# Step behind the last attention in an order of its own: output projection and second norm inside the MLP loop

**Trace summary.** The page is one execution under the profiler, slowest core; times in us unless marked ns, Lnnn a source line. Parts: engine busy times, 40 slices in busy tenths (PEclk is TensorE's granted clock), DMA queues, the critical chain, the costliest instruction groups (busy, mean ns, idle before and its releaser), DMA issues.

```text
span 2231.9 us, 63249 instructions
## 1 busy us (share of the span) xinstructions
PE 2147.7 (96%) x20080; PEld 1804.2 (81%) x20080; DVE 1693.3 (76%) x4340; ACT 1250.9 (56%) x2618; POOL 1042.9 (47%) x1300
## 2 busy tenths in 40 slices
PE   5899999999999999999999999999899999999998
PEld 3688888888888888888888888888778888787877
DVE  5677777777777677767877777778788888888873
ACT  1566666666655555556666666666554454545442
POOL 2345544454545445545554455445544434343433
PEclk7899999999999999999999999999999999999999
DMA  6422222222322221222232112212222111111210
GB/s 211 152 67 64 65 71 71 63 68 84 98 71 67 71 66 61 66 77 85 84 101 75 62 60 69 76 64 71 86 69 74 54 67 57 64 62 59 69 58 15
DMA packets 164911, 166.12 MB, mean 74 GB/s; under 512 B 29440, under 2 KB 144000, under 8 KB 164800
## 3 DMA queue, kind: packets, MB, share of 16 engines
q1 hardware_dynamic: 164800, 164.69, 22.8%
HBM read 58.47 MB, written 4.39 MB: 28 GB/s over the span
## 4 chain that ended last, share of the span: by engine, by line
PE 87%; DVE 7%; issue 3%; SPq 2%; DMA 1%; POOL 0%; ACT 0%; DVEq 0%; POOLq 0%; ACTq 0%
PE B L370 36%; PE B L528 15%; PE B L697 10%; PE B L674 7%; PE B L475 7%; PE B L537 4%; DVE NEGM L1017 3%; PE B L547 2%; PE B L631 2%; PE B L448 2%; SPq L1469 1%; DVE HF L1167 0%; SPq L240 0%; PE B L418 0%; DVE G L1024 0%
## 5 line engine op out<-in xcount | busy, mean ns | idle before, releaser
L878 ACT ACTIVATE PR<-B 128x512 f32<-128x512 f32 (+1 forms) x1024 | 505.0, 570 | 288.6 <-PE B L674 285.7
L1354 POOL TENSOR_TENSOR GHl<-G,GHh 128x256 fp32r<-128x256 f32 x512 | 377.4, 737 | 475.7 <-ACT GHh L852 288.5
L1017 DVE TENSOR_REDUCE NEGM<-B 128x2 f32<-128x512 f32 x768 | 484.6, 681 | 84.1 <-PE B L475 84.0
L370 PE MATMUL B<-H2h,W1h 128*128 128x256 f32 x1280 | 397.6, 311 | 3.1 <-issue 3.1
L370 PE MATMUL B<-H2h,W1l 128*128 128x256 f32 x1280 | 363.3, 284 | 0.0
L370 PE MATMUL B<-H2l,W1h 128*128 128x256 f32 x1280 | 362.6, 283 | 0.0
L852 ACT ACTIVATE G<-B,VEC 128x256 f32<-128x256 f32 x384 | 182.1, 474 | 285.1 <-PE B L370 285.1
L528 PE MATMUL B<-W2h,GHh 128*128 128x256 f32 x1024 | 296.9, 290 | 1.7 <-POOL GHl L1354 1.7
L528 PE MATMUL B<-W2l,GHh 128*128 128x256 f32 x1024 | 290.1, 283 | 0.0
L528 PE MATMUL B<-W2h,GHl 128*128 128x256 f32 x1024 | 289.4, 283 | 0.0
L370 PEld LDWEIGHTS B<-H2h,W1h 128*128 128x128 f32 x1280 | 244.4, 191 | 44.1 <-issue 26.0
(11 more groups left out here) (169 smaller groups left out, 4644.5 us busy)
## 6 DMA issues: line engine op xcount, KB each, us to landing
QS<-QHL SPq DMA_DIRECT2D x768, 64.0 KB, 2.1
KS<-KHL SPq DMA_DIRECT2D x768, 64.0 KB, 2.1
GA<-gate_scratch SPq DMA_DIRECT2D x48, 256.0 KB, 3.2
GM<-gate_scratch SPq DMA_DIRECT2D x48, 256.0 KB, 3.4
RAW<-in_w SPq DMA_DIRECT2D x36, 256.0 KB, 3.1
QS<-MT SPq DMA_DIRECT2D x256, 4.0 KB
GA<-in_rows_last SPq DMA_DIRECT2D x16, 256.0 KB, 3.1
GM<-in_rows_last SPq DMA_DIRECT2D x16, 256.0 KB, 3.2
```

The lines of the kernel that those rows point to most:

```text
L370: last = nc.tensor.matmul(dst, w[i], x[j], start=(first_k and n == 0), stop=(last_k and n == 2))
L878: nc.scalar.activation(PR[:, h % PRING].rearrange("p k q -> p (k q)")[:, 0:n], src[:, 0:n], ACT.Exp, scale=SCALE).then_inc(ac_exp, 1)
L1017: last = nc.vector.tensor_reduce(NEGM[:, :, c], src, op=ALU.max, axis=AX.X, negate=True)
L1354: nc.gpsimd.tensor_tensor(GH[1][:, j % RING, :], G[:, j % RING, :], GH[0][:, j % RING, :].bitcast(F32), ALU.subtract).then_inc(po_gl, 1)
```

**Starting point.**

| what | before |
|---|---|
| time, median of 3 runs | 2232.45 us (2231.54 to 2233.49) |
| the profiled execution's own time | 2234.19 us |
| its span in the profile | 2231.9 us |
| TensorE (PE) busy | 2147.7 us, 96% of the span |
| VectorE (DVE) busy | 1693.3 us, 76% |
| ScalarE (ACT) busy | 1250.9 us, 56% |
| GpSimd (POOL) busy | 1042.9 us, 47% |
| chain that ended last | PE 87%, DVE 7%, issue 3% |
| mean granted TensorE clock | 0.986 of full speed |

**Task.**

```python
h = _rmsnorm(x, g1) * (1.0 + scale1[:, None, :]) + shift1[:, None, :]
x = x + _mha(h, w_qkv, b_qkv, w_ao, b_ao, n_head)      # with rotary positions
h = _rmsnorm(x, g2) * (1.0 + scale2[:, None, :]) + shift2[:, None, :]
x = x + _ffn(h, w_fc, b_fc, w_fo, b_fo)                # w_fc: 256 x 2048, swiglu; w_fo: 1024 x 256
```

**Change tried.** In step 64 alone (`s.tail`), TensorE does the transposes of the attention's outputs behind `down(0)` instead of `down(1)`, the output projection behind `down(1)` instead of `down(2)`, and the transposes of the second norm behind `down(3)` instead of behind the last `down(7)`. VectorE, ScalarE and GpSimd take the residual, the statistics, the normalisation and the modulation of tile 63 at the matching places between their MLP work. The modulated result goes into H1, the first norm's buffers, and `up` of tile 63 reads it from there. The functions that are taken out further down move up unchanged but for the lines shown.

```diff
--- before.py
+++ after.py
@@ -317,6 +317,7 @@
                 self.r, self.lr, self.sr, self.nr, self.r_done = stage(t - 1)
                 self.m, self.lm, self.sm, self.nm, self.m_done = stage(t - 2)
 
+                self.tail = fixed and t == NTILE
                 self.table_m = (t - 1) // NSEQ if fixed else layer
 
         def seq(s):
@@ -495,7 +496,10 @@
                 def up(j):
 
                     m, dst = s.m, bank(3 - j % 2)
+                    x = H1 if isinstance(m, int) and m == NTILE - 1 else H2
                     if j == 0:
+                        if x is H1:
+                            pe.wait_ge(dv_g, NJ * (m - NSEQ * ROPE))
                         weights(s.lm, "1", s.sm, *((0, 4, 2, 6) if s.lm == ROPE else (0, 2)))
                         pe.wait_ge(dv_h2, m + 1)
                         pe.wait_ge(po_h2, m + 1)
@@ -508,9 +512,9 @@
                         pe.wait_ge(ac_g, NJ * m + j - 1)
                     if j == NJ // 2:
                         weights(s.lm, "1", s.sm, *((1, 5, 3, 7) if s.lm == ROPE else (1, 3)))
-                    last = project(dst[:, 0, :], cols(W1, j * P), H2)
+                    last = project(dst[:, 0, :], cols(W1, j * P), x)
                     if s.lm == ROPE:
-                        last = project(dst[:, 1, :], cols(W1, DFF + j * P), H2)
+                        last = project(dst[:, 1, :], cols(W1, DFF + j * P), x)
                     last.then_inc(pe_up, 1)
 
                 def down(j, tiles=range(NT)):
@@ -718,15 +722,19 @@
                     outputs_to_tokens()
                 up_if(2)
                 down_if(0)
+                if s.tail:
+                    outputs_to_features()
                 up_if(3)
                 down_if(1)
-                if s.r is not None:
+                if s.tail:
+                    output_projection()
+                elif s.r is not None:
                     outputs_to_features()
                 scores_if(0)
                 scores_if(1)
                 up_if(4)
                 down_if(2)
-                if s.r is not None:
+                if s.r is not None and not s.tail:
                     output_projection()
                 scores_if(2)
                 scores_if(3)
@@ -734,6 +742,8 @@
                 down_if(3)
                 if s.q is not None:
                     norm_1()
+                if s.tail:
+                    norm_2()
                 up_if(6)
                 down_if(4)
                 if isinstance(s.a, int) and s.a == 0:
@@ -854,7 +864,7 @@
                         last.then_inc(ac_g, 1)
                     if j == 1:
                         new_weights(FIRST)
-                    if j == 3 and s.r is not None:
+                    if j == (2 if s.tail else 3) and s.r is not None:
                         outputs_hi(s)
                     if j == 4:
                         new_weights(EARLY)
@@ -1077,6 +1087,38 @@
                     at_least(dv, pe_h1, before)
                     normalise(XQ, tokens(sequence), MV1, RS1, dv_xn1, layer == ROPE)
 
+                def residual_1():
+                    dv.wait_ge(pe_wo, s.r + 1)
+                    if s.lr == ROPE:
+                        add_to_x(s.sr, po_xb1, s.r, bank(WO_BANK)).then_inc(dv_wo, 1)
+                    else:
+                        multiply(bank(WO_BANK), GA, sp_ga, s.r).then_inc(dv_wo, 1)
+
+                def normalise_2():
+                    if s.r is not None:
+                        dv.wait_ge(po_rs2, s.r + 1)
+                        if s.lm != ROPE:
+                            at_least(dv, po_x2, s.m_done)
+                        normalise(TOK, tokens(s.sr), MV2, RS2, dv_xn2, s.lr == ROPE)
+
+                def modulate_2():
+
+                    if s.r is None:
+                        return
+                    at_least(dv, po_h1, s.q_done)
+                    dv.wait_ge(pe_h2, s.r + 1)
+                    for f in range(KD):
+                        last = nc.vector.tensor_scalar(HF[:, f, :], bank(NORM2_BANK[s.lq == ROPE])[:, f, :],
+                                                       COND[:, s.lr, C_S2 + f, seq(s.sr)], COND[:, s.lr, C_B2 + f, seq(s.sr)],
+                                                       ALU.mult, ALU.add)
+                    last.then_inc(dv_f2, 1)
+                    dv.wait_ge(dv_f2, s.r + 1)
+                    if s.tail:
+                        nc.vector.tensor_copy(H1[0][:], HF[:]).then_inc(dv_h2, 1)
+                    else:
+                        at_least(dv, pe_up, NJ * s.m_done)
+                        nc.vector.tensor_copy(H2[0][:], HF[:]).then_inc(dv_h2, 1)
+
                 def statistics_2():
                     if s.r is not None:
 
@@ -1096,6 +1138,17 @@
                         if s.q is not None:
                             statistics_1(s.q, s.sq, s.lq)
                         split_lo(dv, nc.vector.tensor_tensor, dv_w, split_in(s, FIRST))
+                    if s.tail:
+                        if j == 2:
+                            outputs_lo()
+                        elif j == 3:
+                            residual_1()
+                            statistics_2()
+                        elif j == 4:
+                            normalise_2()
+                        elif j == 5:
+                            modulate_2()
+                        continue
                     if j == 3:
                         if s.a is not None:
                             maximum(0)
@@ -1142,13 +1191,6 @@
                         multiply(bank(7), GM, sp_gm, s.m).then_inc(dv_dn, 1)
                 maxima(7)
 
...
                 def split_q():
                     if s.q is not None:
                         split_qk(s, pe_q, QHL, 1, V_BQ, dv_qh, dv_q)
@@ -1156,21 +1198,6 @@
                 def split_k():
                     if s.q is not None:
                         split_qk(s, pe_k, KHL, 3, V_BK, dv_kh, dv_k)
-
...
 
                 def evacuate(half):
 
@@ -1367,6 +1396,14 @@
                         residual_1(s)
                     if j == NJ - 2:
                         low_1(s)
+                    if j == 3 and s.tail:
+                        rstd(MV2, RS2, TV2, dv_mv2, po_t2, po_rs2, s.r, s.lr)
+                    if j == 5 and s.tail:
+                        po.wait_ge(dv_f2, s.r + 1)
+                        po.wait_ge(dv_h2, s.r + 1)
+                        nc.gpsimd.tensor_tensor(H1[1][:], HF[:], H1[0][:].bitcast(F32), ALU.subtract).then_inc(po_h2, 1)
+                if s.tail:
+                    return
                 if s.r is not None and s.lr == ROPE:
                     rstd(MV2, RS2, TV2, dv_mv2, po_t2, po_rs2, s.r, s.lr)
                 if s.m is not None and s.lm != ROPE:
```

More of the change, by code:

```diff
@@ L1143, in body @@
                 maxima(7)
[L1145 to L1150, removed]
                 def split_q():
@@ L1158, in split_k @@
                         split_qk(s, pe_k, KHL, 3, V_BK, dv_kh, dv_k)
[L1160 to L1173, removed]
                 def evacuate(half):
```

**After the run.** The kernel needs nearly the same time, 0.23% less.

The changed kernel takes 2228.55 us (median of 19 runs, 2224.97 to 2237.42), the kernel before in the same set 2233.88 us (19 runs, 2231.54 to 2238.78). The ratio is 0.9977, with a 95% interval of 0.997 to 0.9983: faster by 5.1 us of 2233.88, between 3.8 and 6.7. The forecast was 6.6 us less and 2225.9 us, with a range that ended at 2228.0 us. In the later set, to which the ratios of the experiments refer, the kernel before has a median of 2234.87 us (32 runs, of which one, of 7321.88 us, belongs to the slow state and is left out of the ratios).

What follows compares the result with a forecast made beforehand. TensorE was taken to bound steps 64 and 65, idle only between them. Removing that idle time (4.65 us) and the slower clock behind it (1.9 us) gives 6.6 us less: 2225.9 us, range 2224.0 to 2228.0 us.

Steps and rivals of the forecast that it cites:

- The joint: Between tile 62's last down matmul and tile 63's first up matmul: 5.42 us less 0.11 and 0.66 gives 4.65 us.
- The clock: First 18 up matmuls of tile 63: granted clock stays at 1.00 instead of 0.50, about 2.0 us for 3.94, gaining 1.9.
- The moved pieces find their inputs in time: Inside step 64: earlier transposes and projection find inputs within some tenths of a us; no new stall of size.
- The way to a loss that it named: Step 64: three moved TensorE pieces each wait 3.08 us; 9.2 lost against 6.6 gained, about 2235 us; chance of slower 0.02.
- The sum: Between and behind steps 64 and 65: 4.65 us of idle time plus 1.9 us of clock, 6.6 us in all.
- The range: Whole kernel's time: 2224.0 to 2228.0 us around a likeliest 2225.9 us.

**Why the prediction was right in its mechanism and wrong in its time.**

The prediction said that the change would be faster by 6.6 us, because TensorE would no longer stand between the last down matmul of tile 62 and the first up matmul of tile 63. The direction and the main cause are right. The time it gave, 2225.9 us with a range up to 2228.0, is not: 2228.55 us were measured. Two steps failed: a wait of the moved work that its sum put at nothing took 0.77 us, and the range was laid around a reference that came out 1.43 us higher. It gave a chance of 0.90 to a gain of over 0.2%; the measured 0.23% lies only just above that mark, which is inside the interval of 0.17 to 0.30%.

- **The joint (right).** It forecast that the 5.42 us between those two matmuls would shrink to one pace. The trace has 0.12 us. This is the main cause of the measured gain: 5.30 us, part of which is paid again inside step 64.
- **The clock (right).** It forecast 1.9 us, from 18 matmuls that took 3.94 us behind the joint at a granted clock of 0.50, the 1.2 GHz level. They now take 2.15 us at 1.00, the 2.4 GHz level, so it is 1.8 us. The forecast had their pace as 0.11 us, from 36 matmuls counted in 4.00 us; that count takes in those that only reach into the stretch, and the starts lie 0.12 us apart. A run of the kernel before with unused matmuls in the joint shows this share alone: with the joint as long as ever, step 65 fell from 19.35 to 17.65 us. The Trainium skill says on "TensorE: Matmul & The Clock Gate", in Part 1 on the HAM clock gate, that idle TensorE falls to 1.2 GHz and activity brings 2.4 GHz back; the trace agrees, with 0.50 behind a joint in which TensorE did only four transposes, and 1.00 where it was kept busy.
- **The moved pieces find their inputs in time (wrong).** It said that the earlier transposes and the earlier projection would find their inputs within some tenths of a us, and gave this no term in the sum. The transposes of the attention's outputs and the projection had no wait. The second norm's transposes waited 0.77 us, from 2198.45 to 2199.22. (The way to a loss that it named, all three pieces waiting 3.08 us each, falls with this: one of the three waited.) Residual, statistics, reciprocal root on GpSimd and normalisation stand in one chain behind the projection, and VectorE's normalisation took 1.07 us instead of 0.61, as GpSimd's low part of block 4 ran at the same time. With that low part held back it took 0.62 us, the wait fell to 0.30 us, and step 64 from 22.32 to 21.86 us; so 0.47 us of the wait were the meeting with GpSimd, and 0.30 the chain itself. The Trainium skill, "SBUF — State Buffer", section "Who interferes with whom", says that VectorE's tensor_scalar can need a port pair that it shares with GpSimd, and that whoever comes second waits until the first has ended; the trace agrees, as the first half of the pair, which started 0.07 us behind GpSimd's instruction (2198.02), took 0.81 us instead of 0.35 and ended at 2198.90, behind the end of GpSimd's at 2198.75. The trace of the kernel before had the same price: beside GpSimd's low part the first norm's pair took 1.09 us there.
- **The sum.** Step 64 grew by 1.25 us, the wait of 0.77 and the transposes of about 0.48 (0.66 in the forecast); the joint gave 5.30 and step 65 gave 1.77. That makes 5.82 us in the trace instead of 6.6, and 5.80 in a second trace.
- **The range (wrong).** It was laid around 2232.45 us, the median of three runs that lay within 2 us. In the larger set the kernel before has a median of 2233.88 us and reaches from 2231.54 to 2238.78. So of the 2.65 us between forecast and result, 1.43 are the reference, 0.73 the smaller sum, and 0.49 lie between the 5.82 us of the trace and the 5.33 us of the two medians. This last part is within the interval of the ratio, 3.8 to 6.7 us, and it isn't an effect that any run shows. Neither of the first two alone would have carried the forecast out of its range.
- **Where the scatter comes from.** It lies at the starts of layers 1 and 2, where new weights arrive. The stretch from the end of one attention to the start of the next took 19.72 and 21.49 us there in one trace of the changed kernel and 21.21 and 18.96 us in the next, with all else equal. Both together took 37.62 and 39.41 us in the two traces with the old order and 40.17 to 42.50 in the five with the new one, so whether the change adds to them stays open; the medians leave about 0.5 us for it. Why a transfer comes late in one execution and not in the next was not tried.

A rival cause, that the new place of the result is what empties the joint, falls: with the new order and the result still in H2, the joint takes 0.53 us and 5.19 of the 5.82 us remain. The order gives most of it and H1 about 0.6 us.

**What to carry to other kernels.**

At the end of a software pipeline the stages that used to hide a chain are missing, and its last steps deserve an order of their own: look there for an engine that waits for a chain which could have run beside the work ahead of it. Count such a joint twice, once as idle time and once as the slower clock behind it (here 5.3 and 1.8 us), and then walk the moved chain through its new place instruction by instruction, with what the neighbours do at that moment, and look in the trace before for the same neighbours: the 1.09 us of the slowed pair stood there. A gain of some us in a kernel whose single runs lie 7 us apart is read from marks inside the trace; the range for the absolute time has to hold the scatter of the reference too.

**What the runs showed of the hardware.**

- A VectorE instruction between SBUF buffers took longer beside GpSimd: the normalisation 1.07 us against 0.62 without GpSimd's low part beside it, and the rounding of a hidden block (usually 0.29 us) 0.67 us in the changed kernel, from 2202.36 us, where GpSimd wrote the low part of H1 from 2201.59 to 2202.88 us.
- Matmuls whose results nobody reads, put into the joint of the kernel before, kept the granted clock at 1.00 through its 5.45 us, and this alone was worth 1.67 us in the tail.
